# Two Fourier layers on 8 cores: mixing steps in batches of four, and other idle products

## The diff under test

In `mix`, the inputs of a step are put by GpSimd into `padded`, a tile of zeros with room for four steps: step s of a batch has its 8 columns at 8s of 32. The four steps of a batch thus accumulate in one PSUM bank, each in its own 8 of the 32 partitions of a block, and mask, sum, turn and copy are done once in four steps (four copies of 64 x 64 instead of eight of 64 x 32). The first columns move from steps 4 and 5 to 6, 7 and 8, and the first unit from step 6 to step 8. The idle products become float16 products of 256 columns, in other places and numbers: 8 at the end of `forward`; 6, 34, 20 and 16 in `norms`, where there were 4 and 3 in f32 with 512 columns.

```diff
+BATCH = 4
+def keep_busy(nc, bank, eye, n):
+    words = eye.bitcast(F16)
+    for _ in range(n):
+        nc.tensor.matmul(bank[:, 0:2 * P], words[:, 0:P], words, start=True, stop=True)
...
+            keep_busy(nc, gram_ps, eye, 8)          # end of forward
...
-IDLE_PRODUCTS = 4, 3
+WARM = 6, 34, 20, 16
...
+            nc.gpsimd.memset(padded[:, :, :, :], 0.0).then_inc(cleared, 1)
...
+            keep_busy(nc, ps_idle, w["eye"], WARM[0])
             group_means(3)
-            keep_busy(IDLE_PRODUCTS[0], ps_idle[:, :])
+            keep_busy(nc, ps_idle, w["eye"], WARM[1])
...
             turn_early(5)
+            keep_busy(nc, ps_S[0][:, :, :].rearrange("p a b -> p (a b)"), w["eye"], WARM[2])
             group_means(6)
             turn_early(6)
             turn_early(7)
-            keep_busy(IDLE_PRODUCTS[1], ps_S[0][:, :, :].rearrange("p a b -> p (a b)"))
+            keep_busy(nc, ps_S[0][:, :, :].rearrange("p a b -> p (a b)"), w["eye"], WARM[3])
...
-        FIRST_COLUMNS = {4: range(GROUPS_0 // 2), 5: range(GROUPS_0 // 2, GROUPS_0)}
-        START = 6
+        FIRST_COLUMNS = {6: range(0, 3), 7: range(3, 6), 8: range(6, 8)}
+        START = 8
...
+            def pad(n):
+                if n >= BATCH:
+                    pool.wait_ge(ring_used, CONV_CHUNKS + 2 * (n - BATCH + 1))
+                x, yh, s = XS[n // 2], n % 2, n % BATCH
+                nc.gpsimd.tensor_copy(padded[:, s, :, 8 * s:8 * (s + 1)],
+                                      mixed_in[:, x % 2, x // 2, 16 * yh:16 * (yh + 1), :].rearrange("p (j e) g -> p j (e g)", j=4)
+                                      ).then_inc(padded_ready, 1)
+            for n in range(BATCH):
+                pad(n)
             pool.wait_ge(ring_used, CONV_CHUNKS + len(FW_SHARED))
             nc.gpsimd.memset(planes[:, :, D0_AT + ROWS_0:], 0.0).then_inc(pad_cleared, 1)
             pool.wait_ge(pad_cleared, 1)
+            for n in range(BATCH, 2 * BATCH):
+                pad(n)
...
+            for n in range(2 * BATCH, STEPS):
+                pad(n)
...
-                if 1 <= step <= STEPS:
-                    n = step - 1
-                    g, _, places = group_of(n)
-                    act.wait_ge(T_ready, n + 1)
...
+                if step % BATCH == 0 and step:
+                    act.wait_ge(T_ready, step // BATCH)
+                    for k in range(BATCH // 2):
...
             def pick(n):
-                dve.wait_ge(ring_used, CONV_CHUNKS + 2 * (n + 1))
+                dve.wait_ge(ring_used, CONV_CHUNKS + 2 * BATCH * (n + 1))
...
-                if step < STEPS:
-                    pick(step)
+                if step < STEPS and step % BATCH == BATCH - 1:
+                    pick(step // BATCH)
...
             def mix_modes(n):
-                if n >= 2:
-                    pe.wait_ge(mix_picked, n - 1)
-                x, yh = XS[n // 2], n % 2
+                k, s = divmod(n, BATCH)
+                if s == 0 and k >= 2:
+                    pe.wait_ge(mix_picked, k - 1)
+                pe.wait_ge(padded_ready, n + 1)
...
-                        last = nc.tensor.matmul(ps_mix[n % 2][32 * j:32 * j + 8, :, :].rearrange("p e o -> p (e o)"),
-                                                mixed_in[:, x % 2, x // 2, y:y + 4, :].rearrange("p e g -> p (e g)"),
-                                                weights[:, j % 2 * 512:(j % 2 + 1) * 512], start=True, stop=True,
-                                                tile_position=(0, 32 * j))
+                        last = nc.tensor.matmul(ps_mix[k % 2][32 * j:32 * (j + 1), :, :].rearrange("p e o -> p (e o)"),
+                                                padded[:, s, j, :], weights[:, j % 2 * 512:(j % 2 + 1) * 512],
+                                                start=(s == 0), stop=(s == BATCH - 1), tile_position=(0, 32 * j))
                     last.then_inc(ring_used, 1)
...
-                if 1 <= step <= STEPS:
-                    turn_modes(step - 1)
+                if step % BATCH == 0 and step:
+                    turn_modes(step // BATCH - 1)
```

More of the change, by code:

```diff
@@ L343, in turned_unit, with norms @@
     return image[:, :, :, :].rearrange("p hh (v e) c -> p v hh (e c)", e=2)[:, 2 * u:2 * u + 2]
-def norms(nc, image, modes, gram, apply, S, shared, conv_landed, mixed_in, ps_mix, ring, ring_landed, ring_used, conv, fw,
+def norms(nc, image, modes, gram, apply, S, padded, shared, conv_landed, mixed_in, ps_mix, ring, ring_landed, ring_used, conv, fw,
           late_constants, w):
@@ L456, in _ @@
             pool.wait_ge(cleared, 1)
+            nc.gpsimd.memset(padded[:, :, :, :], 0.0).then_inc(cleared, 1)
+            pool.wait_ge(cleared, 2)
             pool.wait_ge(modes_split, 1)
@@ L647, in _ @@
             nc.tensor.matmul(ps_small[:, 0:C], w["sum_parts"][:, :], gram[:, :], start=True, stop=True).then_inc(products_ready, 1)
-            def keep_busy(n, bank):
-                for _ in range(n):
-                    nc.tensor.matmul(bank, w["eye"][:, :], flat_modes[:, 0:512], start=True, stop=True)
+            keep_busy(nc, ps_idle, w["eye"], WARM[0])
             def group_means(n):
@@ L745, with mix @@
 GROUPS_0 = C // GC
-def mix(nc, image, modes, apply, S, shared, conv_landed, planes, mixed_in, ps_mix, ring, ring_landed, ring_used, conv, fw, w):
+def mix(nc, image, modes, apply, S, padded, shared, conv_landed, planes, mixed_in, ps_mix, ring, ring_landed, ring_used, conv, fw, w):
     D1 = planes[:, :, 0:P].rearrange("p c k -> p k c")
@@ L754, in mix @@
         x_turned = [m.sb(f"x_turned{i}", [P, 2, 4 * P], F16) for i in range(2)]
-        picked = [m.sb(f"picked{i}", [P, 2 * C]) for i in range(2)]
+        picked = w["skip"].rearrange("p d c -> p (d c)")
         lent = modes[:, :, :, :].rearrange("p k r y -> p (k r y)")
@@ L781, in mix @@
         V_ready = m.sem("V_ready")
+        padded_ready = m.sem("padded_ready")
         mix_masked = m.sem("mix_masked")
@@ L962, in _ @@
                     next_unit(u)
-                if 1 <= step <= STEPS:
-                    n = step - 1
-                    g, _, places = group_of(n)
-                    act.wait_ge(T_ready, n + 1)
[L968 to L973, removed]
+                if step % BATCH == 0 and step:
+                    act.wait_ge(T_ready, step // BATCH)
+                    for k in range(BATCH // 2):
+                        g, _, places = group_of(step - BATCH + 2 * k)
+                        if g >= 2 and k == 0:
+                            act.wait_ge(project_ready, g - 1)
+                        for half, i in zip((top, bottom), places):
+                            nc.scalar.activation(
+                                T[g % 2][half, i, :].rearrange("p (h j e) -> p h j e", h=2, e=8),
+                                ps_T[half, 0:P].rearrange("p (j k h e) -> p k h j e", k=BATCH // 2, h=2, e=8)[:, k], ACT.Copy
+                                ).then_inc(T_taken, 1)
                 if step in project_at:
@@ L1013, in pick @@
                 dve.wait_ge(mix_masked, n + 1)
-                if n >= 2:
-                    dve.wait_ge(T_ready, n - 1)
-                nc.vector.tensor_reduce(picked[n % 2][:, :], ps_mix[n % 2][:, :, :].rearrange("p e o -> p o e"), AX.X, ALU.add
+                if n >= 1:
+                    dve.wait_ge(T_ready, n)
+                nc.vector.tensor_reduce(picked[:, :], ps_mix[n % 2][:, :, :].rearrange("p e o -> p o e"), AX.X, ALU.add
                                         ).then_inc(mix_picked, 1)
@@ L1116, in mix_modes @@
                     for j in range(2 * jj, 2 * jj + 2):
-                        y = yh * 16 + 4 * j
-                        last = nc.tensor.matmul(ps_mix[n % 2][32 * j:32 * j + 8, :, :].rearrange("p e o -> p (e o)"),
-                                                mixed_in[:, x % 2, x // 2, y:y + 4, :].rearrange("p e g -> p (e g)"),
-                                                weights[:, j % 2 * 512:(j % 2 + 1) * 512], start=True, stop=True,
-                                                tile_position=(0, 32 * j))
+                        last = nc.tensor.matmul(ps_mix[k % 2][32 * j:32 * (j + 1), :, :].rearrange("p e o -> p (e o)"),
+                                                padded[:, s, j, :], weights[:, j % 2 * 512:(j % 2 + 1) * 512],
+                                                start=(s == 0), stop=(s == BATCH - 1), tile_position=(0, 32 * j))
                     last.then_inc(ring_used, 1)
@@ L1146, in turn_modes @@
                 if n >= 1:
-                    pe.wait_ge(T_taken, 2 * n)
-                nc.tensor.transpose(ps_T[:, 0:P], picked[n % 2][:, :], w["eye"][:, :]).then_inc(T_ready, 1)
+                    pe.wait_ge(T_taken, BATCH * n)
+                nc.tensor.transpose(ps_T[:, 0:P], picked[:, :], w["eye"][:, :]).then_inc(T_ready, 1)
             def project(g):
-                pe.wait_ge(T_taken, 2 * (ends_at[g] + 1))
+                pe.wait_ge(T_taken, ends_at[g] + 1)
```

(10 more changed lines are left out.)

## What the kernel has to compute

```python
def _L1_conv_ref(x, fw1, fw2, W, b):             # fw1, fw2: (64, 64, 32, 32, 2)
    x_ft = jnp.fft.rfft2(xt, s=(M, N)) / scale_fwd
    a = x_ft[:, :, :nm, :nm]                      # nm = 32
    blk1 = _complex_matmul_2d(a, fw1)             # for each of the 32x32 modes, a 64x64 complex product
    blk2 = _complex_matmul_2d(a, fw2)
    out_ft = out_ft.at[:, :, :nm, :nm].set(blk1)
    out_ft = out_ft.at[:, :, N - nm:, :nm].set(blk2)
    out = jnp.fft.irfft2(out_ft, s=(N, M))
    ...
    res = out @ W + b
    return jax.nn.relu(res + out)

x = x + _L0_conv_ref(_gn(x), conv, skip_kernel, skip_bias)   # 16x16 modes
x = x + _L1_conv_ref(_gn(x), fw1, fw2, W, b)
```

## The kernel as it stood

| what | value |
|---|---|
| time, median of 3 runs | 415.6 us (413.73 to 416.12) |
| the profiled execution's own time | 411.82 us |
| its span, slowest core | 410.0 us |
| busy share PE, DVE, ACT, POOL | 85%, 73%, 53%, 14% |
| mask (L1011) and sum (L1016) of the 64 steps, VectorE | 44.3 us and 44.3 us |
| copies out of `ps_T` (L971), ScalarE, x128 | 24.3 us, 190 ns each |
| granted clock in 160-240 us and in 260-320 us of the span | 0.81 and 1.00 |
| loads of the ring, 512 KB each | 122, median 7.2 us to landing |
| last product of the mixing stage, first product of `waves` | 343.9 us, 346.8 us |

### One profiled run, no edit

The page is one execution under the profiler, slowest core; times in us unless marked ns, Lnnn a source line. Parts: engine busy times, 40 slices in busy tenths (PEclk is TensorE's granted clock), DMA queues, the critical chain, the costliest instruction groups (busy, mean ns, idle before and its releaser), DMA issues. The chain is left out here.

```text
span 410.0 us, 8707 instructions; the slowest of 8 cores (402.7 to 410.0 us)
## 1 busy us (share of the span) xinstructions
PE 349.7 (85%) x3407; PEld 188.0 (46%) x3407; DVE 299.8 (73%) x506; ACT 218.2 (53%) x511; POOL 56.7 (14%) x65
## 2 busy tenths in 40 slices
PE   0778789989969779999999999999998994988890
PEld 0445458533353333444444444435443432877780
DVE  0589897256975988877786788887876764988982
ACT  2477784441354466565566466656645543655530
POOL 0033340020012000000000000000501001245550
PEclk9969999967867667888888889999999997999997
DMA  7999960499993556999999999999999960258987
GB/s 191 331 347 320 302 210 2 139 308 316 349 306 126 209 187 193 338 338 293 308 317 294 299 303 294 342 330 344 297 328 315 305 255 2 85 215 347 372 331 297
DMA packets 32904, 110.57 MB, mean 270 GB/s; under 512 B 3040, under 2 KB 5728, under 8 KB 32864
## 3 DMA queue, kind: packets, MB, share of 16 engines
q1 hardware_dynamic: 32576, 109.46, 80.3%
q10 hardware_dynamic: 288, 0.56, 0.5%
HBM read 93.23 MB, written 16.78 MB: 268 GB/s over the span
## 5 line engine op out<-in xcount | busy, mean ns | idle before, releaser
L1118 PE MATMUL ps_mix<-ring,shared 128*8 128x512 f32 x488 | 76.6, 662 | 0.7 <-DMA ring<-in_fw 0.3
L1142 PE MATMUL ps_y<-x_turned,apply 128*128 128x512 f16 x192 | 56.8, 408 | 4.4 <-ACT image L941 4.4
L1006 DVE TENSOR_TENSOR x_turned<-ps_turn,x_turned 128x512 f16<-128x512 f32 x56 | 38.7, 691 | 27.6 <-ACT x_turned L931 27.0
L215 DVE TENSOR_TENSOR parts<-image,parts 128x512 f16<-128x512 f32 (+1 forms) x58 | 42.3, 795 | 19.2 <-ACT parts L182 19.1
L1011 DVE TENSOR_TENSOR ps_mix<-ps_mix,late_constants 128x512 f32<-128x512 f32 x64 | 44.3, 692 | 9.1 <-PE ps_mix L1118 8.7
L941 ACT ACTIVATE image<-ps_y 128x512 f32<-128x512 f32 x64 | 38.5, 601 | 20.9 <-PE ps_y L1130 20.7
L255 PE MATMUL row_ps<-parts,dft_constants 128*64 128x512 f16 (+1 forms) x216 | 28.6, 393 | 21.6 <-DVE parts L215 21.5
L182 ACT ACTIVATE parts<-image 128x512 f16<-128x512 f32 (+1 forms) x72 | 35.2, 570 | 21.2 <-DMA image<-in_x 21.2
L1016 DVE TENSOR_REDUCE picked<-ps_mix 128x128 f32<-128x512 f32 x64 | 44.3, 692 | 2.2
L971 ACT ACTIVATE modes<-ps_T 64x32 f32<-64x32 f32 x128 | 24.3, 190 | 27.6 <-PE ps_T L1148 26.0
L1148 PEld LDWEIGHTS ps_T<-constants,picked 128*128 128x128 f32 x64 | 9.1, 142 | 65.0 <-issue 40.9
(11 more groups left out here) (161 smaller groups left out, 516.2 us busy)
## 6 DMA issues: line engine op xcount, KB each, us to landing
ring<-in_fw SPq DMA_DIRECT2D x122, 512.0 KB, 7.2
out_y<-image SPq DMA_DIRECT2D x14, 1024.0 KB, 6.3
image<-in_x SPq DMA_DIRECT2D x12, 1024.0 KB, 22.9
shared<-in_conv SPq DMA_DIRECT2D x9, 512.0 KB, 10.7
ring<-in_conv SPq DMA_DIRECT2D x7, 512.0 KB, 11.9
shared<-in_fw SPq DMA_DIRECT2D x6, 512.0 KB, 12.3
image<-in_x SPq DMA_DIRECT2D x8, 256.0 KB, 9.0
image<-in_x SPq DMA_DIRECT2D x4, 512.0 KB, 14.8
```

What stands on the lines that cost most here:

```text
L215: nc.vector.tensor_tensor(v[:, :, C:2 * C], quad(t, i), v[:, :, 0:C], ALU.subtract).then_inc(low, 1)
L1006: nc.vector.tensor_tensor(part_of(u, 1), turned_of(u), part_of(u, 0), ALU.subtract).then_inc(turn_split, 1)
L1118: last = nc.tensor.matmul(ps_mix[n % 2][32 * j:32 * j + 8, :, :].rearrange("p e o -> p (e o)"), mixed_in[:, x % 2, x // 2, y:y + 4, :].rea ...
L1142: nc.tensor.matmul(ps_y[:, :], apply[:, q, :], x_turned[u % 2][:, p, :], start=(n == 0), stop=False)
```

## On the chip

Faster: a run takes 1.4% less time than it did.

The changed kernel takes 410.36 us (median of 4 runs, 409.35 to 411.49) beside 415.39 us for the kernel before (413.73 to 416.12): ratio 0.9855, 95% interval 0.9806 to 0.9905. That is 5 us less, where 19 us were forecast. The ratio is taken over the fast runs alone, which leaves out the one of 411.49 us, in which one die ran longer at a lower clock.

What follows compares the result with a forecast made beforehand. TensorE was taken to bound mixing, the weight stream close behind: ending at 323 us by TensorE (15 us less) or 307 us at best by the stream (30 us less). About 19 us off gave 397 us, range 387 to 408 us.

Steps and rivals of the forecast that it cites:

- The first unit near 143 us: Mixing stage: with eight steps ahead of the units the stream keeps running, and the first unit starts near 143 us.
- TensorE needs 180 us from the first unit to the end of mixing: Mixing stage: at today's clocks TensorE needs about 180 us from 143 us, ending at 323 us, 15 us less.
- 48 turns are worth 8 to 12 us: Mixing stage: TensorE loses 48 of 64 turns at 328 ns, half overlapped, 8 to 12 us on the path.
- The idle products give 3 to 5 us: Shorter idle products give back 2 to 3 us in the norms and 1 to 2 us ahead of the first mix.
- The sum leaned towards the stream's bound: Whole kernel: about 19 us off; TensorE's bound gives 15 us, the stream's 30 us, nearer if full clock comes earlier.
- VectorE's 66 us are mostly slack: Mixing stage: VectorE loses three quarters of mask and sum, some 66 us of work, mostly slack as it waits more.
- The other side: Mixing steps: gaps in TensorE's work keep the clock near 0.56 for long, about 422 us; chance of slower 0.05.

## Looking back

### Why the kernel gained 5 us and not 19

Forecast were 397 us; measured were 410.4 us. The direction was right, the size was not. The main cause of what was measured: the batches give 3.9 us and the new idle products 2.6 us, each measured alone, while the new order of the first steps gives nothing that can be seen. What it cost is shown for the most part: its last two groups of columns share a step with the first unit, TensorE waits 3.9 us there for VectorE, and within this wait or right after it the granted clock is at 0.50 (1.2 GHz) on every core. With the columns one step earlier, and nothing else changed, the kernel took 406.4 us instead of 410.4 us. (The two gains would add up to 6.5 us; the whole change gave 5.0 us. In the core spans, the mean span of the cores that are at a clock of 0.81 in mid-kernel, over all timed runs, it is 7.0 and 5.9 us, and the difference, 1.1 us with an error of 0.6 us, may be noise.)

**The first unit near 143 us (failed).** The forecast let eight mixing steps pass ahead of the first unit instead of six, and had that unit start near 143 us all the same; this was to turn the new order into time. Averaged over the cores at 0.81, the first unit started at 147.4 us, against 146.2 us before. What was counted were the products of TensorE; what decided was the order of VectorE's program, where two splits stand ahead of the columns that TensorE needs. With the columns moved, it was 143.7 us, and the end of mixing moved with it, from 332.4 to 328.9 us.

**TensorE needs 180 us from the first unit to the end of mixing (too little, failed).** It took 185.0 us on the cores at 0.81, and 185.1 us with the columns moved as well. Two terms of it are known. One is the turns, below. The other is a wait that the forecast did not have: with the first unit two steps later, more steps hold two units, and between 160 and 240 us TensorE waited 2.0 us for ScalarE, against 0.3 us before and with batches alone.

**48 turns are worth 8 to 12 us (too large, failed).** Batches alone took 411.8 us instead of 415.6 us: 3.9 us. The forecast took 328 ns a turn, half of it overlapped, which is 7.9 us and so the low end of its own range; the error is one of place. Up to about 242 us, at a clock of 0.81, TensorE bounds the steps, and 21 turns put back there cost 3.6 us of core span (2.6 us of the stage by itself in the trace), 0.12 to 0.17 us each. After that, at full clock, the weight stream is saturated (DMA share 1.00 at about 325 GB/s, before and after the change), and 21 turns put back cost 1.2 us (0.2 us by the stage), at most 0.06 us each. An estimate from these: step 36 begins near 245 us, so some 27 saved turns count at the first price and 21 at the second, 3.5 to 5.9 us. The wider weights take back up to 1.3 us (eight products in 1.26 us instead of 1.24 us, 64 times), and the first mixing product waits 0.54 us for GpSimd's padding with batches alone, where it waited 0.30 us before. That leaves 2 to 4.4 us; measured were 3.9 us. The limit after 242 us also takes back part of what is gained ahead of it: with the idle products alone step 36 began at 250.0 us and mixing ended at 335.6 us, with the whole change at 244.7 and 332.4 us (cores at 0.81), so that of 5.3 us gained by step 36 there were 3.2 us left at the end.

**The idle products give 3 to 5 us (a little too large, and the way there not as told).** Alone they gave 2.6 us, 2.9 us in core spans. The forecast had all of it ahead of the first mixing product. In the whole change that product started at 123.5 us on the cores at 0.81 instead of 124.3 us, so less than 1 us earlier; with the idle products alone 1.6 us earlier on six cores and 6 us later on two. Where the rest comes from was not separated. Some cores lose by the new idle products, or at least with them: in the five profiled executions that have them, nine of 40 cores fell to half clock for 14 to 17 us in layer 0's mixing and began to mix at 128 to 131 us. In the three with the old ones it was one of 24. Why was not tested and stays open.

**The sum leaned towards the stream's bound (failed).** The forecast took some 19 us between 15 us (TensorE at today's clocks) and 30 us (the stream alone), on the chance that a warmer start brings full clock earlier. It did not: in every profile the cores that are held at 0.81 come to it near 81 us and leave it near 242 us, whatever the idle products. What full clock would be worth is seen within the profiled execution of the changed kernel. Cores 2 and 3, at full clock apart from stretches at half, took 175 us from the first unit to the last mixing product, where the six cores at 0.81 took 185.0 us. Core 3 ended its mixing at 316.9 us and its span at 389.3 us; core 2, which had been at half clock in layer 0's mixing, at 328.6 and 400.5 us; the six cores at 0.81 ended mixing at 332.4 us on average and their spans between 401.8 and 407.4 us. The time is that of the slowest core, so it is set by those. The bound itself was off too: 124 us and 181 us of stream make 305 us and not 307 us, and the stream's 333 GB/s was 325 GB/s at full clock after the change, so not even core 3 came near it.

**VectorE's 66 us are mostly slack (right).** Mask and sum went from 88.6 to 22.2 us of VectorE's time, and the whole kernel gained 5 us.

**The other side** (gaps hold the clock near 0.56 for a long stretch, 422 us) did not happen: 10 us at 0.50 around 145 us on most cores (17 us on the slowest), and the kernel before had 3 to 14 us of it there. What came new is the idle time, part of the 3.9 us that the columns a step earlier gave back. How much of these is the wait itself and how much the low clock was not separated.

### What to carry to other kernels

When work is moved between steps, follow each engine's own program order in the step that receives it: an engine with much slack (here VectorE, 58% busy) still stops TensorE if what is wanted stands behind something that waits. Price removed work by the stage it is removed from: the same turn was worth 0.12 to 0.17 us where TensorE was the bound and at most 0.06 us where the weight stream was. And where cores run at different clocks, read every gain from the cores that end last.

### What the runs showed of the hardware

The granted clock of 0.81 is neither of TensorE's two levels (1.2 and 2.4 GHz). It began at 80 to 82 us and ended at 240 to 243 us of the span on each core that had it, before the change and in each variant, with stretches at 0.50 in between; TensorE was busy when it began and when it ended. Not all cores had it. Over all timed runs 148 cores had a mean clock above 0.912, and they make 74 whole pairs (0 and 1, 2 and 3, 4 and 5, 6 and 7): no core was spared the 0.81 without its partner. The same stretch on core 3 and on core 1 of one execution, after the change (window, its length, busy times of PE, PEld, DVE, ACT and POOL with instructions, granted clock, DMA share, GB/s):

```profile
170.00:180.00 10.00, 10.00 (x85) 4.63 (x83) 5.19 (x9) 6.07 (x14) 0.83 (x4) 1.00 0.99 304
```

```profile
170.00:180.00 10.00, 9.75 (x74) 4.59 (x72) 5.80 (x9) 7.10 (x16) 0.42 (x2) 0.81 0.98 324
```
